# Roots of three norms by ScalarE's square root and one by a power on GpSimd, with x handled tile by tile

### What does this kernel compute?

```python
# x: (128, 32, 256); emb: one row of 256 for each sequence
def cond(x, emb):                       # 16 heads of 16
    scale, shift = split(emb @ W_emb + b_emb)
    xn = rms_norm(x, g_norm) * (1 + scale) + shift
    q, k, v = heads(xn @ W_qkv)
    q, k = rms_norm(q, g_q), rms_norm(k, g_k)     # over the 16 of a head
    o = softmax(q @ k.T / 4) @ v
    return o + o @ W_out
def ffn(residual):
    h1 = rms_norm(residual, ln1_w)
    attn = causal_attention(h1, Wq, Wk, Wv) @ Wo.T
    mod = 0.1 * tanh(attn @ A)
    h = rms_norm(residual, ln2_w)
    gate = silu(h @ W_in.T + mod * (h @ A) @ B)
    return residual + (gate * (h @ W_up.T)) @ W_down.T
out = x + ffn(cond(x, emb))
# every rms_norm: x * rsqrt(mean(x*x) + 1e-6) * w
```

### What does the change do?

The roots of x, q and k become a square root on ScalarE, for each tile by itself, and a reciprocal on VectorE. The residual's becomes an addition and a power on GpSimd. ScalarE loads the table of the exponential ahead by a step of its own. x of block 0 is loaded, normed and turned by tile, and the embedding's weights and conditions come as one load in whole rows into a buffer that waits for nothing; in0 and in1 no longer wait for the embedding's products. The scaling of in and up weights becomes a step apart ("weigh") from their split. The scores of a block become two steps, TensorE gets other filler products ("warm"), and all five lists have a new order. The number of filler steps ahead of a_qk0 of block 0 goes from 10 to 11, three products in each.

```diff
 SP_ORDER:
-    x0, emb_s, w_qk0, w_qk1, up1, w_v, qka, wout, wo_a, up0, wv, in0, in1, b0, down0, down1
+    x0a, emb, w_qk0, w_qk1, qka, up1, wo_a, wout, w_v, in0, down1, wv, up0, down0, in1, b0
 ACT_ORDER = [
-    ("load", "emb_t"), ("load", "consts"), ("load", "x1"), ("x_square", 0), ("x_square", 1), ("a_square0", 0), ("hi", "up1"), ("a_square1", 0), ("hi", "qka0"),
-    ("a_v_out", 0), ("a_square1", 1), ("a_square0", 1), ("a_heads0", 0), ("a_heads1", 0), ("hi", "up0"),
-    ("a_heads0", 1), ("a_exp0", 0), ("a_exp1", 0), ("hi", "qka1"), ("a_v_out", 1), ("a_exp1", 1), ("a_exp0", 1),
-    ("r_square", 0), ("v2_hi", 0), ("hi", "in1"), ("r_hi", 0), ("r_square", 1), ("b_v_out0", 0), ("r_norm1", 1),
+    ("load", "x0b"), ("load", "consts"), ("load", "x1"), ("x_root1", 0), ("x_root0", 0), ("x_root0", 1), ("x_root1", 1),
+    ("a_square0", 0), ("hi", "qka1"), ("a_square1", 0), ("a_root0", 0), ("weigh", "up1"), ("a_square1", 1),
+    ("hi", "up1"), ("a_root1", 0), ("a_root1", 1), ("a_square0", 1), ("a_heads0", 0), ("a_root0", 1), ("a_heads1", 0),
+    ("a_heads0", 1), ("exp_table", 0), ("a_v_out", 0), ("a_exp0", 0), ("a_exp1", 0), ("hi", "qka0"), ("a_exp0", 1),
+    ("a_v_out", 1), ("a_exp1", 1), ("r_square", 0), ("weigh", "up0"), ("hi", "up0"), ("v2_hi", 0), ("r_hi", 0),
+    ("weigh", "in0"), ("r_square", 1), ("b_v_out0", 0), ("r_norm1", 1), ("b_k_out1", 0), ("r_norm0", 1),
...
 POOL_ORDER = [
-    ("mt_zero", 0), ("warm_zero", 0), ("x_shift0", 1), ("x_shift1", 1), ("lo", "up0"), ("lo", "up1"), ("lo", "in0"),
-    ("b_weigh1", 0), ("b_weigh0", 0), ("lo", "down0"), ("hi", "down1"), ("f_lo0", 0), ("b_weigh1", 1),
+    ("warm_zero", 0), ("eps", 0), ("mt_zero", 0), ("half", 0), ("x_shift1", 1), ("x_shift0", 1), ("lo", "up1"),
+    ("r_rms", 0), ("r_rms", 1), ("hi", "down1"), ("lo", "up0"), ("lo", "down1"), ("b_weigh1", 0), ("b_weigh0", 0),
+    ("lo", "in0"), ("lo", "down0"), ("f_lo0", 0), ("f_lo1", 0), ("b_weigh0", 1), ("b_weigh1", 1), ("f_lo2", 0),
...
+        def root(eng, name, n, dst, src):
+            eng.tensor_scalar(src, src, EPS, None, ALU.add).then_inc(root_eps, 1)
+            eng.wait_ge(zeros, nth(POOL_ORDER, ZEROS, ("half", 0)))
+            eng.wait_ge(root_eps, n + 1)
+            eng.tensor_tensor(dst, src, minus_half[:, :], ALU.pow).then_inc(done[name][n], 1)
...
+                elif name[:6] == "a_root":
+                    t = int(name[-1])
+                    own = slice(2 * H * t, 2 * H * (t + 1))
+                    after(act, f"a_sum{t}", n)
+                    act.activation(root_a[n][:, own], ss[n][:, own], ACT.Sqrt, bias=eps[:, 0:1]).then_inc(done[name][n], 1)
...
                 elif name in ("a_scale0", "a_scale1"):
-                    after(dve, "a_rms", n)
+                    after(dve, f"a_root{t}", n)
+                    dve.reciprocal(rx[n][:, own], root_a[n][:, own]).then_inc(done[name][n], 1)
```

More of the change, by code:

```diff
@@ L42, with nth @@
     CONSTS += _width
-LOADS = ["emb_s", "emb_t", "consts", "w_qk0", "w_qk1", "w_v", "wout", "wo_a", "wv", "qka",
+LOADS = ["emb", "consts", "w_qk0", "w_qk1", "w_v", "wout", "wo_a", "wv", "qka",
          "in0", "in1", "up0", "up1", "down0", "down1", "b0"]
+WEIGHED = ("in0", "in1", "up0", "up1")
 SPLITS = ["qka0", "qka1", "in0", "in1", "up0", "up1", "down0", "down1", "b0"]
-SCALED_FIRST = ("in0", "in1", "up0", "up1")
 WARM = 3
+ZEROS = ("warm_zero", "mt_zero", "half", "eps")
+def nth(order, kinds, step):
+    return [s for s in order if s[0] in kinds].index(step) + 1
 def load_of(split):
@@ L68 @@
     "b_q", "b_k", "b_v0", "b_v1", "b_q_out", "b_k_out", "b_v_out0", "b_v_out1",
-    "b_scores", "b_max0", "b_max1", "b_less0", "b_less1", "b_exp0", "b_exp1", "b_rowsum0", "b_rowsum1", "b_weigh0", "b_weigh1",
+    "b_scores0", "b_scores1", "b_max0", "b_max1", "b_less0", "b_less1", "b_exp0", "b_exp1", "b_rowsum0", "b_rowsum1", "b_weigh0", "b_weigh1",
     "b_flip0", "b_flip1", "b_pv", "m_tanh", "m_mul", "m_turn", "m_out",
 ]
-APART = ["x_norm", "x_scale", "x_shift", "a_v_out", "a_heads0", "a_heads1", "r_norm", "r_hi", "b_q_out", "b_k_out", "b_v_out0",
+APART = ["x_shift0", "x_shift1", "a_v_out", "a_heads0", "a_heads1", "r_norm", "r_hi", "b_q_out", "b_k_out", "b_v_out0",
@@ L76 @@
          "b_v_out1", "b_weigh0", "b_weigh1", "m_out"]
 SP_ORDER = [
[L80 to L83, removed]
+    ("load", "x0a"), ("load", "emb"), ("load", "w_qk0"), ("load", "w_qk1"), ("load", "qka"), ("load", "up1"),
@@ L84 @@
+    ("load", "wo_a"), ("load", "wout"), ("load", "w_v"), ("load", "in0"), ("load", "down1"), ("load", "wv"),
+    ("load", "up0"), ("load", "down0"), ("load", "in1"), ("load", "b0"), ("b_move", 0), ("b_move", 1), ("f_store1", 0),
+    ("f_store0", 0), ("f_store0", 1), ("f_store1", 1),
 ]
 PE_ORDER = [
-    ("warm", 0), ("warm", 1), ("warm", 7), ("warm", 8), ("warm", 9), ("warm", 11), ("warm", 12), ("emb_shift", 0),
-    ("warm", 13), ("warm", 15), ("emb_scale", 0), ("x_turn", 0), ("warm", 19), ("a_qk0", 0), ("a_qk1", 0),
[3 rows of a table removed]
@@ L91 @@
-    ("r_turn", 0), ("b_v0", 0), ("b_k", 0), ("b_q", 0), ("b_v1", 0), ("r_turn", 1), ("b_scores", 0), ("b_k", 1),
[5 rows of a table removed]
+    ("warm", 0), ("warm", 2), ("warm", 6), ("warm", 100), ("warm", 102), ("warm", 104), ("warm", 106), ("warm", 108),
+    ("x_turn0", 0), ("x_turn1", 0), ("warm", 110), ("emb_scale", 0), ("emb_shift", 0), ("warm", 114), ("warm", 116),
[10 rows of a table added]
 ]
 ACT_ORDER = [
[9 rows of a table removed]
[11 rows of a table added]
 ]
 DVE_ORDER = [
-    ("x_rms_0", 0), ("x_rms_1", 0), ("x_rms_2", 0), ("x_rms_3", 0), ("x_rms_4", 0), ("x_rms_5", 0), ("x_rms_6", 0),
@@ L111 @@
-    ("shift_cols", 0), ("g_col", 0), ("x_rms_7", 0), ("cols", 0), ("x_norm0", 0), ("x_norm1", 0), ("scale_cols", 0),
[19 rows of a table removed]
+    ("g_col", 0), ("x_norm1", 0), ("cols", 0), ("x_norm0", 0), ("scale_cols", 0), ("x_scale0", 0), ("shift_cols", 0),
[6 rows of a table added]
+    ("r_lo", 0), ("r_add", 0), ("b_q_out", 0), ("r_lo", 1), ("r_add", 1), ("b_max0", 0), ("b_max1", 0), ("hi", "b0"),
[6 rows of a table added]
 ]
 POOL_ORDER = [
[4 rows of a table removed]
[4 rows of a table added]
 ]
@@ L168, in bass_adaln_attention_ffn @@
         small = sb("small", [P, 5])
+        minus_half = sb("minus_half", [P, TB])
+        eps = sb("eps", [P, 1])
+        warm_exp = sb("warm_exp", [P, 1])
         warm_in = sb("warm_in", [P, 256], BF16)
@@ L197, in bass_adaln_attention_ffn @@
         ssr, rr = each("ssr", [P, TB]), each("rr", [P, TB])
-        nw = each("nw", [P, 4, TB * 2 * H])
+        root_x, root_a = each("root_x", [P, TB]), each("root_a", [P, TB * 2 * H])
         th16, m16 = each("th16", [P, TB, R]), each("m16", [P, TB, R])
@@ L213, in bass_adaln_attention_ffn @@
         flat_th = th[:, :, :, :].rearrange("p k c n -> p (k c n)")
-        w_shift_cond = flat_th[:, 0:KT * (D + B)].rearrange("p (k n) -> p k n", k=KT)
-        w_emb = [flat_gu[:, 0:KT * D].rearrange("p (k n) -> p k n", k=KT), w_shift_cond[:, :, 0:D]]
-        condT = w_shift_cond[:, :, D:D + B]
+        emb = kp[0][:, 0:KT * (2 * D + B)].rearrange("p (k n) -> p k n", k=KT)
+        w_emb = [emb[:, :, 0:D], emb[:, :, D:2 * D]]
+        condT = emb[:, :, 2 * D:2 * D + B]
         wvn = vj[0][:, :, :, :].rearrange("p b t r -> p (b t r)").rearrange("p (k n) -> p k n", k=KT)
@@ L255, in bass_adaln_attention_ffn @@
         v_moved = [sem(f"v_moved{n}") for n in range(NB)]
-        warm_zero = sem("warm_zero")
-        x_loaded = [sem(f"x_loaded{n}") for n in range(NB)]
+        zeros = sem("zeros")
+        x_loaded = {name: sem(f"{name}_loaded") for name in ("x0a", "x0b", "x1")}
         out_stored = sem("out_stored")
         summed = [[sem(f"{x}_summed{t}") for t in range(TB)] for x in "ab"]
-        newton = {name: [sem(f"{name}_steps{n}") for n in range(NB)] for name in ("x_rms", "a_rms")}
-        newton["r_rms"] = newton["x_rms"]
+        root_eps = sem("root_eps")
         m_steps = sem("m_steps")
@@ L268, in bass_adaln_attention_ffn @@
         once = {name: sem(name) for name in ("emb_scale", "emb_shift", "scale_cols", "shift_cols", "cols", "g_col",
-                                             "masks", "head_masks", "m_mm", "mblk", "own", "v2_mm", "v2_split", "v_ones", "mt_zero")}
+                                             "masks", "head_masks", "m_mm", "mblk", "own", "v2_mm", "v2_split", "v_ones")}
         def wait(eng, s, n, per=1, k=None):
@@ L321, in sbuf_steps @@
                 eng.wait_ge(once["shift_cols"], 1)
-                after(eng, "x_scale", n, t + 1)
+                after(eng, f"x_scale{t}", n)
                 xmv = tile_of(xm[n], t)
                 sh = shiftT[:, :, n * SEQS + 4 * t:n * SEQS + 4 * t + 4]
-                eng.tensor_tensor(xmv, xmv, sh.unsqueeze(3).to_broadcast([P, KT, 4, S]), ALU.add).then_inc(done["x_shift"][n], 1)
+                eng.tensor_tensor(xmv, xmv, sh.unsqueeze(3).to_broadcast([P, KT, 4, S]), ALU.add).then_inc(done[name][n], 1)
             elif name[1:-1] == "_weigh":
```

(191 more changed lines are left out.)

31 lines of the change are left out of this document (removed), and 65 rows, old and new, of tables (ACT_ORDER, BLOCK_STEPS, DVE_ORDER, PE_ORDER).

### Where does the old version spend its time?

The page is one execution under the profiler, slowest core; times in us unless marked ns, Lnnn a source line. Parts: engine busy times, 40 slices in busy tenths (PEclk is TensorE's granted clock), DMA queues, the critical chain, the costliest instruction groups (busy, mean ns, idle before and its releaser), DMA issues.

```text
span 103.1 us, 2624 instructions; the slowest of 8 cores (98.4 to 103.1 us)
## 1 busy us (share of the span) xinstructions
PE 92.2 (89%) x1046; PEld 75.7 (73%) x1046; DVE 65.1 (63%) x176; ACT 48.6 (47%) x104; POOL 28.1 (27%) x26
## 2 busy tenths in 40 slices
PE   4978999999796793949999999999999999999990
PEld 3767515639484563629969957999999999999990
DVE  0047557989899899939457679389866061452841
ACT  1330039989999959353596952455200343120000
POOL 3000000400049300000004750856981350540500
PEclk9996559999999999755899999999999999999999
DMA  1989999730000500940001210212000000011002
GB/s 10 201 228 290 318 305 340 246 152 2 0 6 3 159 0 8 260 146 0 0 36 72 62 40 6 102 50 58 0 0 6 3 0 6 0 45 56 0 0 102
DMA packets 6779, 8.56 MB, mean 83 GB/s; under 512 B 656, under 2 KB 5392, under 8 KB 6768
## 3 DMA queue, kind: packets, MB, share of 16 engines
q1 hardware_dynamic: 6080, 7.77, 24.6%
q10 hardware_dynamic: 688, 0.63, 2.5%
HBM read 7.35 MB, written 1.05 MB: 81 GB/s over the span
## 4 chain that ended last, share of the span: by engine, by line
PE 59%; DVE 22%; DMA 11%; issue 4%; ACT 1%; ACTq 1%; DVEq 0%
PE b_banks L521 14%; PE gate_up_banks L521 11%; DMA xa<-in_x 11%; PE down_bank L761 6%; PE x_bank L761 5%; PE a_banks L521 3%; DVE mx L847 2%; PE x_bank L514 2%; DVE ss L937 2%; PE a_banks L577 2%; PE down_bank L514 2%; DVE tok L955 2%; PE a_banks L508 2%; DVE nw L835 2%; DVE wqkv_lo L355 2%
## 5 line engine op out<-in xcount | busy, mean ns | idle before, releaser
L344 POOL TENSOR_TENSOR gl<-gu,gh 128x512 fp32r<-128x512 f32 x7 | 9.0, 1286 | 15.6 <-ACT gh L362 9.9
L353 POOL TENSOR_TENSOR win_lo<-th,win_hi 128x1024 fp32r<-128x1024 f32 x1 | 2.4, 2381 | 21.2 <-ACT win_hi L362 21.2
L353 POOL TENSOR_TENSOR wup_lo<-stage,wup_hi 128x1024 fp32r<-128x1024 f32 x2 | 4.8, 2394 | 10.2 <-ACT wup_hi L362 10.2
L546 PE MATMUL gate_up_banks<-warm_in 128*128 128x256 bf16 x30 | 5.9, 372 | 1.5 <-POOL warm_in L1014 1.5
L809 ACT ACTIVATE th<-b_banks 128x512 f32<-128x512 f32 x4 | 2.4, 600 | 8.3 <-PE b_banks L741 8.3
L362 ACT ACTIVATE kp<-a_banks,kmask 128x256 f32<-128x256 f32 (+1 forms) x12 | 5.9, 571 | 0.8 <-PE a_banks L521 0.8
L988 DVE SCALAR_TENSOR_TENSOR th<-th,gate_up_banks 128x512 f32<-128x512 f32 x4 | 2.7, 687 | 5.3 <-ACT th L809 5.3
L353 POOL TENSOR_TENSOR wdn_lo<-stage,wdn_hi 128x1024 fp32r<-128x1024 f32 x2 | 4.8, 2423 | 4.2 <-DVE wdn_hi L364 4.2
L546 PEld LDWEIGHTS gate_up_banks<-warm_in 128*128 128x128 bf16 x30 | 4.0, 137 | 2.7 <-POOL warm_in L1014 1.5
L577 PE MATMUL a_banks<-wqk,xm 128*128 128x512 f32 x8 | 5.8, 860 | 0.2 <-DVE xm L325 0.2
L325 POOL TENSOR_TENSOR xm<-xm,shiftT 128x256 f32<-128x256 f32 x2 | 1.2, 614 | 17.0 <-DVE xm L927 17.0
(11 more groups left out here) (242 smaller groups left out, 325.7 us busy)
## 6 DMA issues: line engine op xcount, KB each, us to landing
stage<-in_w_upT SPq DMA_DIRECT2D x2, 512.0 KB, 11.9
stage<-in_w_downT SPq DMA_DIRECT2D x2, 512.0 KB, 5.6
stage<-in_qka SPq DMA_DIRECT2D x1, 528.0 KB, 12.5
wqk<-in_w_qkv SPq DMA_DIRECT2D x2, 256.0 KB, 9.4
th<-in_w_inT SPq DMA_DIRECT2D x1, 512.0 KB, 12.4
gu<-in_w_inT SPq DMA_DIRECT2D x1, 512.0 KB, 11.5
kept<-vs SPq DMA_DIRECT2D x2, 256.0 KB, 2.6
vj<-kept SPq DMA_DIRECT2D x16, 32.0 KB, 1.8
```

The lines of the kernel that those rows point to most:

```text
L344: eng.tensor_tensor(gl[:, c % 2], gu[:, c % 2], raw(gh[:, c % 2]), ALU.subtract).then_inc(f_lo[c % 2], 1)
L353: ins = eng.tensor_tensor(lo_ap, st, raw(hi_ap), ALU.subtract)
L546: pe.matmul(GUb[:, 0, 0:256], warm_in[:, 0:P], warm_in[:, :], start=True, stop=True)
```

### What were the times without the change?

| | us |
|---|---|
| three runs | 103.85, 104.80, 104.89 |
| median | 104.8 |
| span of the profiled execution (slowest core, 0) | 103.1 |
| spans of all cores | 98.4 to 103.1 |
| TensorE busy / weight loads | 92.2 / 75.7 |
| VectorE busy | 65.1 |
| ScalarE busy | 48.6 |
| GpSimd busy | 28.1 |

### Faster or slower?

Run time went up by 1.8%.

The changed kernel is slower. Its four runs took 106.21, 106.72, 109.69 and 109.78 us (median 108.2) against a median of 104.84 us; the ratio to the kernel before is 1.0182, 95% interval 1.0098 to 1.0267. Runs disturbed by a lower clock on some cores, here the two longest, are left out of every ratio, and where too few remain no ratio is given.

The account below looks back on a forecast made before the run. TensorE was taken to bound the kernel from 46 us, a VectorE-ScalarE handover before that. A later stage starting 3.0 us earlier plus 0.5 us of clock took 104.8 to 101.3 us, range 98.0 to 104.6 us.

Parts of the forecast that it names:

- The new order of loads and a changed order on TensorE I count at nothing: Whole kernel, start included: reordered loads and TensorE's reordered list were given no effect on the time, 0 us.
- The gain of the stage in the middle, 3.0 us: Between 13 and 46 us: 4.6 us of root work off the path, less handovers, square roots and table load, leaves 3.0 us.
- half a table load, 0.6 us: ScalarE, 18 to 32 us: one more load costs 1.28 us; moving up0's split behind the attention frees more, yet 0.6 charged.
- two handovers of 0.2 us at each of four roots: Roots in the middle stage: passing work to ScalarE or GpSimd, charged 1.0 us in all with the square roots themselves.
- The strongest way to the other side: Residual's two GpSimd powers take 2 us each and ScalarE bounds: start about 1 us later, 106 us; slower by over 1%: 0.09.
- A gain is how much earlier that stage starts: Later stage, TensorE-bound from 46 us: no product added or removed, so an earlier start (3.0 us) is the gain.
- The clock at 42 to 48 us: TensorE at clock 0.56 waiting for the residual's norm: a shorter wait may keep the clock up, perhaps 0.5 us gained.

### Why was the prediction wrong?

The forecast was 101.3 us, faster; the kernel became 1.8% slower. The main cause is a late start, which the forecast counted at nothing. With TensorE's list altered at the start alone (the embedding's products ahead of the turning of x, 21 filler products in the idle time) the changed kernel ran at 0.9947 of the kernel before, where the whole change ran at 1.0182: 2.35% or about 2.5 us of the time hang on it, more than the whole loss, and the two intervals (0.9877 to 1.0016, and 1.0098 to 1.0267) do not meet. That alteration does more than undo the loss: ScalarE's first square then comes at 14.1 us, 0.9 us ahead of the kernel before.

- **"The new order of loads and a changed order on TensorE I count at nothing": this step failed.** ScalarE's first square of q and k came at 18.7 us instead of 15.0. The products of the embedding stood in TensorE's list behind the turning of x, which waited until 10.1 us for VectorE, and VectorE for the constants (landed at 8.4 us). The turning itself began no later than before (9.8 us in both kernels, median of eight cores); what had run ahead of it now ran behind it. TensorE idled 4.8 us, and the 16 products then took 3.43 us, against 1.86 us with fillers ahead of them. The granted clock fell within the idle time or just after it and stood at 0.50 for 6.8 to 10.3 us on every core (7.4 to 17.7 us on core 3), where the kernel before had it there for 3.4 to 6.9 us on seven cores and not at all on one. The Trainium skill, "TensorE: Matmul & The Clock Gate", Part 1, gives the clock gate two states, 1.2 GHz when idle and 2.4 GHz when busy; the rows of this stretch agree, since the ratio of the two durations is 1.8 with the clock at 0.50 and at 1.00. With the products ahead of the turning of x but no fillers, the first square came at 15.9 us, and at 14.1 us with both. So the place is worth 2.8 us and the fillers 1.8. The late start could not hide, because ScalarE then works without a gap until the residual's norm: 22.2 of 24 us between 18 and 42 us.

- **The gain of the stage in the middle, 3.0 us: the size came out, its make-up did not.** From ScalarE's first square to the first split product the stage took 26.8 us after and 29.8 before. But the forecast drew it from the roots. With the roots alone changed, in the old orders, this stretch took 30.3 us and the kernel 0.9948 (0.989 to 1.0006) of the time before. The small steps did leave VectorE (the six reciprocals it got from 13 us on took 1.7 us), and ScalarE was the engine that the rest waited for: it got a table load (1.28 us) and the roots (0.3 us each). Divided at ScalarE's square of block 0's residual, which follows the first attention, the stretch ahead took 22.9 us before, 23.8 with the roots alone and 21.4 in the changed kernel; the one behind took 6.9, 6.4 and 5.4 us. So the roots alone cost 0.9 us ahead of the residual's square and gave 0.5 back behind it, and the orders gave the rest. One part of them can be named: the scaling and split of up0, 2.2 us of ScalarE's time, moved from ahead of that square to behind it (40.9 to 43.1 us on core 3), where ScalarE otherwise waits for the norm and where the same work on in1 had stood; in1's went into the later stage, ahead of the first gate product. The forecast named this move too, and charged half a table load, 0.6 us, for load and move together. Further parts of the reordering were not taken apart. A smaller slip stands in the same sum: as it is worded, two handovers of 0.2 us at each of four roots, it makes 1.6 us, not the 1.0 with the square roots in it that was charged.

- **The strongest way to the other side named the wrong steps.** The way to 106 us was to be GpSimd's power at 2 us for each of the residual's roots, with ScalarE becoming the engine that all wait for. The power took 0.72 us with its addition's 0.22 ahead of it, and each root on ScalarE 0.3 us. The roots alone made nothing slower. That all would wait for ScalarE was right. Its three table loads were one more than counted (one for the square at 2.2 us and one for the root at 4.6 us, before the constants had landed, so off the path). The time came near that side's 106 us, but by the late start, which it did not name.

- **"A gain is how much earlier that stage starts": this step failed too.** The later stage is not a fixed length. From the first split product to the end it took 53.4 us before, 55.4 after, and 57.2 with the start mended, where it began 3.7 us earlier than in the kernel before and yet ended 0.1 us later. The values' way through memory bounds b_pv, the second attention's product with its values: copy, store, eight reads, and in the trace of the changed kernel TensorE waited 2.5 us for them on core 3, 0.8 to 2.2 us on five others and not on cores 1 and 4. On ScalarE the copy stood behind 2.6 us of work on in0, in1 and the next block; on GpSimd block 1's residual root held the low part of up0, whose buffer the load of b_rows waits for. The copy moved forward alone sent the store out 2.3 us earlier and gained nothing at the reads: the store, right behind that load, took 4.5 us instead of 2.1 (core 7). With the root put behind the low part as well, the load was out of the way and the store took 3.0 to 4.1 us; b_pv and the last addition came 1.1 us earlier (medians of eight cores). The times do not bear this gain out: the ratio to the kernel before was 1.0277 (1.0101 to 1.0452), against 1.0182 for the whole change. With the start and the copy altered together the kernel ran at 0.9837 (0.9731 to 0.9944), by two runs. So this part of the loss is read from traces and not shown by times.

- **The clock at 42 to 48 us stayed up**, as hoped. But in the kernel before only core 0, the slowest, had that drop (0.56; the others 1.00), and the forecast took its rows for all. That core's last addition ended at 101.0 us, the others' at 96.3 to 98.4. With the drop gone the slowest core's last addition came only 1.3 us later (101.0 to 102.3 us), the median core's 2.8 (98.2 to 101.0). What the drop is worth to the kernel's time was not tested apart.

With the start mended another 0.6 us went behind the first gate product. TensorE had waited 1.4 to 2.5 us for b_pv, and on six cores its granted clock then stood at 0.50 for 3.4 us; the two cores without that took as long behind the gate product as the changed kernel (36.7 and 36.8 us). What stays open: why two cores with the same wait kept the clock, and how the 2.1 us lost in the later stage divide beyond the two orders tried.

### What carries over to other kernels?

A change to the order of in-order queues has to be priced at every queue, the first microseconds too: follow each product whose data has landed and ask what stands ahead of it in its engine's list. Taking work from one busy engine and giving part of it to another that is just as busy need not pay (here 0.9948, no gain clear of 1); look at both rows of the window. For a step that begins a long way through memory, ask what weight preparation stands ahead of it, and look up the load that it will meet before it is moved. Before a stretch that the slowest core shows goes into the sum, see whether the other cores show it.

### What did the runs show of the hardware that was not expected?

- Changing ScalarE's table cost 1.28 us and no more: the work before the third load ended at 30.75 us, the load began at 30.77, and the exponential behind it at 32.06. The Trainium skill, "ScalarE: Activation LUTs", section "What ACT_TABLE_LOAD costs", gives about 1283 ns for the load and about 1380 ns more for a drain at every switch. The first figure agrees, the second doesn't show in these rows, and the measurement decides. A square ahead of a square root also brought a load of its own (2.18 and 4.62 us).
- GpSimd's power of 128x2 numbers took 0.72 us, and the addition ahead of it 0.22 us.
- VectorE's reciprocal of 128x32 took 348 ns, where one of 128x16 had taken 248 ns, and one of 128x1 takes 154 ns.
- A store of 256 KB took, from issue to the first dependent read, 2.0 to 3.1 us when it went out 2.8 us behind a load of 384 KB, 3.8 to 5.7 us when 0.45 us behind it, and 3.0 to 4.1 us when 5.7 us behind it, with the DMA engines idle for 2 us or more just before it (over eight cores). The kernel before, without a load near, had 3.1 to 4.0 us. So the store that went out alone was not the fastest; why stays open.
- TensorE's granted clock also stood at 0.81: with the roots alone changed on six cores, from 19 to 22 us on until 24 to 37 us, and with the start mended on four cores, with and without the copy moved, from 19 to 20 us on until 23 to 35 us.
